# Two attentions in plain float32, two images stacked on the partition halves, in a kernel of attention and experts

### What is the reference?

```python
# x: (8, 256, 64) after the reshape; D = 8, 16 experts, hidden 128
f, g, v = x @ Wf + bf, x @ Wg + bg, x @ Wh + bh            # (8, 256, 8)
s = einsum('bnd,bmd->bnm', g, f)
o = einsum('bnm,bmd->bnd', softmax(s), v) @ Wo + bo
x = gamma * o + x
y = layernorm(x)
x = x + einsum('bnm,bmd->bnd', softmax(y @ y.T / sqrt(64)), y)
z = layernorm(x)
dispatch = top-2 of softmax(z @ gate_w + gate_b), renormalised, as a (token, 16) matrix
h = silu(z @ w1[e]) * (z @ w2[e])                           # all 16 experts
x = x + sum over e of (h @ w3[e]) * dispatch[:, e]
```

### What does the change do?

Both attentions work on plain float32. `xT`, `fs`, `gs` and `yT` hold 256 columns with image 0 on partitions 0 to 63 and image 1 on partitions 64 to 127. Two tiles are transposed by one instruction. Projections use a block-diagonal weight. Scores are matmuls over the 64 rows of one image. Row 0 of each half of `fs` is 1, and the negated row maximum is added to row 0 of `gs`, so that the transposed scores come out shifted. The attended values go to 32-row strips and the output projection sums them. The normalised rows are written with one operation per tile, after the reciprocal root. For the experts, z is split into high and low halves before its transposition. The router logits are one plain float32 matmul. Inputs come in eight transfers instead of four, and biases are issued by GpSimd. The split of the expert weights moves from the step `s` to two later steps.

In the functions of the engines the diff below shows the new lines; the lines that they replace are in the kernel above.

```diff
-    F0, G0, V0, R0, SMALL = 0, P, 2 * P, 2 * P + 16, 2 * P + 16 + E
+    W0, G0 = 3 * D, 3 * D + E
+    PAIR = IPB * C + 2
+    B0, O0 = G0, G0 + 2
...
         SECTIONS = [
-            (WHOLE, ["xT", "f", "g", "v", "s", "rows"]),
-            (HALVES, ["sT", "oT", "o0", "o0_mult", "o0_add", "bn1", "var1", "eps1", "yc", "y"]),
+            (WHOLE, ["xT", "fgv", "s", "rows"]),
+            (HALVES, ["sT", "oT", "o0", "o0_mult", "o0_add", "bn1", "var1", "eps1", "w_early", "y"]),
             (WHOLE, ["yT"]),
-            (HALVES, ["sc", "ctx", "ctx_mult", "ctx_add", "bn2", "var2", "eps2", "zc", "z"]),
+            (HALVES, ["sc", "ctx", "ctx_mult", "ctx_add", "bn2", "var2", "eps2", "w_late", "z", "zhl"]),
             (WHOLE, ["zT"]),
             (HALVES, ["lg", "top", "index"])]
+        def quarter(b, step):
+            if step in ("w_early", "w_late") and b % 2:
+                return b // 2 + (2 if step == "w_late" else 0)
+            return None
...
+                for i in range(IPB):
+                    sp.dma_start(x_sb[:, tiles(b), :].rearrange("p (j i) c -> p i j c", i=IPB)[:, i],
+                                 x_view[:, IPB * b + i]).then_inc(x_in[b], 16)
+            sp.wait_ge(zeroed, 2)
+            sp.dma_start(wo_st[1:1 + D, 1:1 + C], Wo).then_inc(wo_in, 16)
+            sp.dma_start(wo_st[0:1, 1:1 + C], bo.rearrange("(a c) -> a c", a=1)).then_inc(wo_in, 16)
...
+            pool.wait_ge(zeroed, 1)
+            for k, bias in enumerate((bf, bg)):
+                pool.dma_start(bias_row[0:1, k, :].rearrange("a (i n) -> a i n", n=HALF)[:, :, 1:1 + D],
+                              bias.partition_broadcast(IPB).unsqueeze(0)).then_inc(brow_in, 16)
+            pool.dma_start(bias_v[:], bh.partition_broadcast(P)).then_inc(bias_in, 16)
+            pool.dma_start(bias_r[:], gate_b.partition_broadcast(P)).then_inc(bias_in, 16)
+            pool.dma_start(gamma_c[:], gamma.partition_broadcast(P)).then_inc(bias_in, 16)
             def attend(b, step):
+                q = quarter(b, step)
+                if q is not None:
+                    es = slice(4 * q, 4 * q + 4)
+                    pool.wait_ge(w12_hi_ok, q + 1)
                     nc.gpsimd.tensor_tensor(w12_lo[:, es, :], w12[:, es, :], w12_hi[:, es, :].bitcast(F32),
                                             ALU.subtract).then_inc(w12_ok, 1)
...
             def attend(b, step):
                 b0, b1 = bank[2 * b], bank[2 * b + 1]
                 if step == "xT":
                     act.wait_ge(xT_ready, b + 1)
+                    nc.scalar.activation(xT[:, b], b0[:, 0:TOK], ACT.Copy).then_inc(xT_ok, 1)
+                if step == "fgv":
                     act.wait_ge(g_ready, b + 1)
+                    nc.scalar.activation(gs[:, b], b1[:, 0:TOK], ACT.Identity,
+                                         bias=bias_c[:, 1:2]).then_inc(g_ok, 1)
+                q = quarter(b, step)
+                if q is not None:
+                    es = slice(4 * q, 4 * q + 4)
+                    act.wait_ge(w12_in[q], 16 * 4)
                     nc.scalar.activation(w12_hi[:, es, :], w12[:, es, :], ACT.Copy).then_inc(w12_hi_ok, 1)
                 if step == "sT":
+                    for i, src in enumerate((b0, b1)):
                         act.wait_ge(sT_ready[i], b + 1)
                         nc.scalar.activation(probs[:, b, i].rearrange("p m n -> p (m n)"), src[:],
                                              ACT.Exp).then_inc(e0_ok[i], 1)
                 if step == "oT":
                     act.wait_ge(oT_ready, b + 1)
+                    nc.scalar.activation(oT[:, b], b0[:, 0:TOK], ACT.Copy).then_inc(oT_ok, 1)
                 if step == "yT":
                     act.wait_ge(yT_ready, b + 1)
+                    nc.scalar.activation(yT[:, b], b0[:, 0:TOK], ACT.Copy).then_inc(yT_ok, 1)
                 if step == "sc":
                     for i, src in enumerate((b0, b1)):
                         act.wait_ge(sc_ready[i], b + 1)
                         nc.scalar.activation(probs[:, b, i].rearrange("p m n -> p (m n)"), src[:], ACT.Exp,
                                              bias=score_bias[:, 0:1], scale=SCORE_SCALE).then_inc(e1_ok[i], 1)
+                if step == "zhl":
+                    act.wait_ge(z_ok, b + 1)
+                    nc.scalar.activation(split_i(zhl[:, b, :, 0]), all_ln(b), ACT.Copy).then_inc(z_hi_ok, 1)
                 if step == "zT":
                     act.wait_ge(zT_ready, b + 1)
+                    nc.scalar.activation(zs[:, b], b1[:], ACT.Copy).then_inc(zs_ok, 1)
...
+                nc.vector.tensor_copy(bias_c[:], dup[:, B0:B0 + 2])
+                after("wv")
+                for i in range(IPB):
+                    nc.vector.tensor_copy(wfg[rows64(i), :, HALF * i + 1:HALF * i + 1 + D],
+                                          dup[rows64(i), 0:2 * D].rearrange("p (k d) -> p k d", k=2))
+                    nc.vector.tensor_copy(wv[rows64(i), i], dup[rows64(i), 2 * D:3 * D])
+                nc.vector.tensor_copy(wr[:], dup[:, W0:W0 + E]).then_inc(small_ok, 1)
             def attend(b, step):
                 b0, b1 = bank[2 * b], bank[2 * b + 1]
+                if step == "xT" and b == 0:
+                    weights_in()
+                if step == "fgv":
+                    dve.wait_ge(fv_ready, b + 1)
                     if b == 0:
+                        dve.wait_ge(small_ok, 1)
+                        dve.wait_ge(bias_in, 16 * 3)
+                        dve.wait_ge(const_ok, 2)
+                    nc.vector.tensor_scalar(fs[:, b], b0[:, 0:TOK], bias_c[:, 0:1], None, ALU.add)
+                    nc.vector.tensor_tensor(v_sb[:, b, :, 1:1 + D],
+                                            b0[:, TOK:TOK + T * D].rearrange("p (t d) -> p t d", t=T),
+                                            bias_v[:].unsqueeze(1).broadcast_to([P, T, D]),
+                                            ALU.add).then_inc(fv_ok, 1)
                     if b == 0:
+                        dve.wait_ge(wo_in, 16 * 2)
+                        nc.vector.tensor_scalar(wo_st[:, 1:1 + C], wo_st[:, 1:1 + C], gamma_c[0:D + 1, 0:1], None,
+                                                ALU.mult).then_inc(wo_scaled, 1)
                 if step == "s":
                     for i, src in enumerate((b0, b1)):
                         dve.wait_ge(s_ready[i], b + 1)
+                        if b == 0 and i == 0:
+                            after("neg_max")
+                        nc.vector.tensor_reduce(neg_max[:, b, :, HALF * i],
                                                 src[:].rearrange("p (j n) -> p j n", j=JT),
                                                 AX_X, ALU.max, negate=True).then_inc(max_ok[i], 1)
                 if step == "rows":
+                    dve.wait_ge(rows_ready, b + 1)
+                    nc.vector.tensor_tensor(gs[:, b], gs[:, b], b0[:, 0:TOK], ALU.add).then_inc(shift_ok, 1)
+                    if b == 0:
+                        dve.wait_ge(wo_ready, 1)
+                        for i in range(IPB):
+                            c0 = (C + 1) * i
+                            last = nc.vector.tensor_copy(wo_blk[rows64(i), c0:c0 + C + 1], bank[1][rows64(i), i:i + C + 1])
+                        last.then_inc(wo_ok, 1)
                 if step == "o0":
                     dve.wait_ge(o0_ready, b + 1)
+                    did(nc.vector.reciprocal(rden[:, b].rearrange("p (j i) -> p j i", i=IPB), dens(b1)), b, step)
                 if step == "o0_mult":
                     after(b, "o0")
+                    did(nc.vector.tensor_tensor(split_i(tmp[:, b]), sums(b1), split_i(over(rden[:, b], C)),
                                                 ALU.mult), b, step)
                 if step == "o0_add":
                     after(b, "o0_mult")
                 if step == "ctx":
                     dve.wait_ge(ctx_ready, b + 1)
+                    did(nc.vector.reciprocal(rden[:, b].rearrange("p (j i) -> p j i", i=IPB), dens(b0)), b, step)
                 if step == "ctx_mult":
                     after(b, "ctx")
+                    did(nc.vector.tensor_tensor(split_i(tmp[:, b]), sums(b0), split_i(over(rden[:, b], C)),
                                                 ALU.mult), b, step)
                 if step == "ctx_add":
                     after(b, "ctx_mult")
                     prior, done = ("var1", var1_ok) if step == "eps1" else ("var2", var2_ok)
                     after(b, prior)
                     nc.vector.tensor_scalar(var_eps[:, b], mv[:, b, :, 1], LN_EPS, None, ALU.add).then_inc(done, 1)
                 if step in ("y", "z"):
+                    src, ready, done = (t1, rstd1_ok, y_ok) if step == "y" else (t2, rstd2_ok, z_ok)
                     dve.wait_ge(ready, b + 1)
+                    for t in range(T):
+                        last = nc.vector.tensor_scalar(tile_ln(b, t), src[:, b, t], mv[:, b, t, 0:1],
```

(173 more changed lines are left out.)

173 lines of the change are left out of this document (16 added, 157 removed).

### Where does the old version spend its time?

How to read it: one execution, slowest core, us unless ns; L and a number is a source line. 1 busy time by engine, 2 the same in 40 slices (tenths; PEclk the granted TensorE clock), 3 DMA queues, 4 the chain that set the end, 5 groups by cost and what they waited for, 6 DMA issues and landing times.

```text
span 180.9 us, 2453 instructions
## 1 busy us (share of the span) xinstructions
PE 160.3 (89%) x796; PEld 105.3 (58%) x796; DVE 124.0 (69%) x346; ACT 74.7 (41%) x125; POOL 53.5 (30%) x50
## 2 busy tenths in 40 slices
PE   3599999936997297899999999999999999999993
PEld 2358888824996185574545556455556555555553
DVE  6659981897767799657676665666756767676760
ACT  2649763654652023563343433434353342522220
POOL 3000990413004400000253522335222252503730
PEclk9969999995899655599999999999999999999999
DMA  4167800000000000069579506960016940000000
GB/s 118 33 193 202 158 4 0 0 4 2 0 0 0 2 4 0 7 158 209 104 166 197 101 9 166 207 122 1 0 43 162 211 88 2 0 4 29 2 2 29
DMA packets 13953, 12.38 MB, mean 68 GB/s; under 512 B 3636, under 2 KB 9780, under 8 KB 13940
## 3 DMA queue, kind: packets, MB, share of 16 engines
q1 hardware_dynamic: 13620, 12.21, 30.5%
q10 hardware_dynamic: 320, 0.01, 0.1%
HBM read 11.56 MB, written 0.66 MB: 68 GB/s over the span
## 4 chain that ended last, share of the span: by engine, by line
PE 70%; DVE 21%; POOL 5%; DMA 1%; issue 1%; ACT 0%
PE bank L729 67%; DVE neg_max L581 3%; POOL rstd L379 3%; POOL rstd L383 2%; DVE stats L614 2%; PE bank L746 2%; PE bank L848 1%; DVE zs L544 1%; DVE top_i L659 1%; DMA x_sb<-in_x_dram 1%; DVE mv L619 1%; DVE ks L561 1%; DVE ln L634 1%; DVE qs L544 1%; DVE tmp L593 1%
## 5 line engine op out<-in xcount | busy, mean ns | idle before, releaser
L691 DVE TENSOR_TENSOR probs<-sil,bank 128x512 f32<-128x512 f32 x64 | 43.9, 687 | 27.9 <-ACT sil L480 25.3
L480 ACT ACTIVATE sil<-bank 128x512 f32<-128x512 f32 x64 | 38.1, 597 | 56.4 <-PE bank L729 56.4
L729 PE MATMUL bank<-zs,w_hi 128*128 128x512 f32 x128 | 55.6, 435 | 1.6 <-DVE lg L648 1.6
L390 POOL TENSOR_TENSOR acc<-acc,xo 128x512 f32<-128x512 f32 x26 | 33.5, 1290 | 77.6 <-DVE xo L712 77.3
L729 PE MATMUL bank<-zs,w_lo 128*128 128x512 f32 x128 | 52.3, 409 | 0.0
L729 PEld LDWEIGHTS bank<-zs,w_hi 128*128 128x128 f32 x128 | 25.3, 198 | 25.2 <-ACT sil L480 17.0
L729 PE MATMUL bank<-probs,w_sb 128*64 128x512 f32 x128 | 34.0, 616 | 0.0
L729 PEld LDWEIGHTS bank<-zs,w_lo 128*128 128x128 f32 x128 | 25.3, 197 | 4.6
L712 DVE TENSOR_TENSOR xo<-bank,dd 128x512 f32<-128x512 f32 x28 | 19.4, 692 | 5.5 <-PE bank L729 4.7
L374 POOL TENSOR_TENSOR w_lo<-dd,w_hi 128x1024 fp32r<-128x1024 f32 x4 | 9.5, 2396 | 15.4 <-ACT w_hi L431 15.4
L729 PEld LDWEIGHTS bank<-probs,w_sb 128*64 128x64 f32 x128 | 6.7, 135 | 12.4 <-issue 12.4
(11 more groups left out here) (111 smaller groups left out, 183.4 us busy)
## 6 DMA issues: line engine op xcount, KB each, us to landing
dd<-dispatch_rows SPq DMA_DIRECT2D x8, 768.0 KB, 10.6
dd<-in_L_ffn_w_dram SPq DMA_DIRECT2D x16, 128.0 KB, 3.1
dd<-dispatch_rows SPq DMA_DIRECT2D x8, 256.0 KB, 4.1
x_sb<-in_x_dram SPq DMA_DIRECT2D x4, 128.0 KB, 2.4
w_sb<-in_L_ffn_w_dram SPq DMA_DIRECT2D x1, 512.0 KB, 4.9
out_dram<-t SPq DMA_DIRECT2D x8, 64.0 KB, 4.8
dispatch_rows<-dT SPq DMA_DIRECT2D x4, 32.0 KB, 1.8
wo_aug<-in_L_conv_Wo_dram SPq DMA_DIRECT2D x2, 2.0 KB
```

Source lines behind the costliest of these rows:

```text
L390: nc.gpsimd.tensor_tensor(acc[:, b % 2], acc[:, b % 2], xo[:, p % 2, :], ALU.add).then_inc(acc_ok, 1)
L480: nc.scalar.activation(sil[:, e % 2, :], h1_bank[e % 2][:], ACT.Silu).then_inc(sil_ok, 1)
L691: nc.vector.tensor_tensor(hid[:, e % HIDS, :], sil[:, e % 2, :], h2_bank[e % 2][:], ALU.mult).then_inc(hid_ok, 1)
L729: return nc.tensor.matmul(out_, lhsT, rhs, start=start, stop=stop)
```

### How fast was the old version?

| | |
|---|---|
| median of 3 runs | 182.99 us (182.75 to 183.31) |
| span of the profiled execution | 180.9 us |
| mean granted TensorE clock | 0.922 |
| PE busy | 160.3 us, 89% of the span |
| DVE busy | 124.0 us, 69% |
| ACT busy | 74.7 us, 41% |
| POOL busy | 53.5 us, 30% |
| chain that ended last, by engine | PE 70%, DVE 21%, POOL 5% |
| first expert matmul starts | 69.07 us |

### What did the forecast say?

A chain over PE, DVE, ACT and POOL before the experts was taken as the bound, expert stage unchanged. 3.2 + 0.6 + 1.0 + 0.9 - 0.5 + 1.0 - 1.0 = 5.2 us off 182.99 gave 177.8 us, range 173.8 to 181.8.

### Faster or slower?

The edit cost 13.0% of the run time.

The changed kernel takes 206.92 us (206.06 to 209.03, 4 runs) against 182.99 us, a ratio of 1.130 with a 95% interval of 1.122 to 1.139. It is slower by about 24 us.

A forecast was written before the change was run, and what follows sets the result against it.

The forecast's parts named there:

- the layer norm's wait for GpSimd: Layer norm, both halves, twice: the wait was said to remain, with no saving or cost in the sum.
- the copies' cost: Split of z before its transposition: with the single router sum, forecast to save 1.0 us net.
- the front: Projections' start to first maximum: about 7 us for 10.2 us, 3.2 us less; a 256-column projection about 0.27 to 0.54 us.
- later inputs: Start of the chain: x in 256-byte pieces and biases issued by GpSimd, about 1.0 us later.
- the end: Ahead of the experts: the z split and the single router sum save 1.0 us net.
- The row maxima: First attention, on DVE: forecast to keep their 4.79 us.
- From the last one to the shifted scores: Behind the row maxima: one add of 256 columns replaces ACT's high half and DVE's low half, 0.6 us less.
- From the scores to the output projection: Attention of a half, all but about 1 us of 7.02 us: four wide output projections for eight save 1.0 us.
- From the last normalised row to the second attention's scores: Ahead of the second attention: one 0.38 us ACT copy instead of high and low halves saves 0.9 us.
- Those scores: Second attention's scores: run where the clock is low and may lose 0.5 us.
- The rival named: Projections and scores: 56 matmuls cost 0.3 us more each, 8.4 us net, ending near 186 us; slower given 0.09.

The follow-up runs named there:

- all three edits: Changed kernel with expert weight splits back in step s, z's split moved ahead of zT, and the two-operation normalisation: 186.86 us, ratio 1.021 to the kernel before.

### Why was the prediction wrong?

The prediction was 177.8 us with a range up to 181.8 us, faster at 0.88. The kernel takes 206.92 us. The main cause is the order of steps that came with the change, in two places, and not the plain float32 scores. With both orders and the old two-operation normalisation put back, and all the plain float32 kept, the kernel took 186.86 us, 20 of the 24 us less.

**Missed: GpSimd's subtraction of the expert weights blocks VectorE's normalisation.** The prediction said that the layer norm's wait for GpSimd remains and gave the moved weight split no term. The split now starts as the second reciprocal root ends, when VectorE is to normalise. One of each eight VectorE operations, 0.31 us otherwise, takes up to 2.39 us, four times over, while GpSimd's 2.4 us subtraction runs. The move alone, made in the kernel before, took it from 183.92 to 192.45 us, 8.5 us, four times the 2.13 us that one product of 256 columns is longer beside the subtraction (2.56 us) than ahead of it (0.43 us). With the split put back in the changed kernel it took 196.99 us, 9.9 us less, of which the operations themselves account for 8.1 us (four times 4.00 - 1.97 us). The Trainium skill, "SBUF — State Buffer", section "Who interferes with whom", says that a VectorE instruction with two SBUF inputs contends with a GpSimd instruction that reads SBUF, that `tensor_scalar` can contend through its two-port modes, and that the later of the two blocks fully. The measured 2.56 us against 0.43 us and the 2.39 us of `tensor_scalar` agree.

**Missed: ScalarE's order.** The split of z of blocks 0 and 1 stands in ScalarE's list ahead of the second half's exponentials, and waits for VectorE. The prediction looked at the copies' cost only. ScalarE starts those exponentials at 70.22 us, though their score matmuls end near 63.5 us, and TensorE idles 7.46 us. With the split of z moved behind both halves the kernel took 197.52 us, 9.4 us less. The wait costs twice: behind it the context matmuls of the second half took 7.09 us and the router 6.84 us at a granted clock of 0.50, and with the split moved 3.79 us at 1.00 and 3.87 us at 0.93.

**Left out: the form of the normalisation.** The prediction gave no term to four operations of 64 columns in place of a subtraction, which ran beside GpSimd's reciprocal roots, and one product. With the weight split back in its place, it takes 2.97 us in that kernel from the variances to the first half's last normalised row, and 2.65 us in the kernel before, 0.3 us a half and 1.2 us in all. This is read from the traces and was not run by itself in that place.

**Wrong in sign: the front.** The prediction took 3.2 us off between the projections' start and the first maximum (about 7 us for 10.2 us), and 1.0 us on for later inputs. Projections start at 12.68 us instead of 8.88 us: x comes in eight transfers issued 0.6 us apart, the last at 5.5 us (before 2.2 us), and the last transposition waits until 9.82 us. Up to the first maximum it then takes 12.64 us, and 8.38 us in the best of the other profiles. Two 256-column projections take 2.05 us, about 1.0 us each, where the prediction had at most 0.54 us for one. In the run with the weight split back, the same four records take 2.05 us at first and 1.11 us from 16.37 us on, 0.55 us each. So the term holds at the fast rate, and the changed kernel's profile has them all at the slow one. The weight loads tell the same, 0.33 us until about 27 us and 0.19 us behind it, though the page's granted clock reads 1.00 there. Before, that clock read 0.50 from 10 to 12 us and 1.00 from 13 us. Together the first shifted scores are 6.45 us late. Of this the late start is 3.80 us. The rest varies with the rate: they are 1.4 us late in the run with the weight split back and 3.1 us late in the one with all three edits. No run changed the transfers of x alone, so their share is read from the trace only.

**Wrong in sign: the end.** z's split and the router were to save 1.0 us net. From the last normalised row to the first expert matmul it now takes 9.3 us (86.28 to 95.58), before 6.0 us. The router's plain float32 matmuls load each tile twice, 32 loads in 6.84 us, where 16 took 3.59 us, both at a granted clock of 0.50. With fp32r halves they took 3.58 us again, but that kernel's 187.24 us beside 186.86 us shows no gain in the time.

**Near right: the steps between.** The row maxima kept their cost (4.97 us for 4.86 us). From the last one to the shifted scores it takes 0.75 us instead of 1.14 us (0.6 us less was forecast). From the scores to the output projection a half takes 5.15 us instead of 6.05 us (1.0 us less was forecast). From the last normalised row to the second attention's scores it is 0.67 us instead of 1.47 us (0.9 us). Those scores, up to their context's start, take 3.71 us instead of 3.15 us (0.5 us more was forecast). These sum to little beside what was missed.

**The rival named was not the main cause.** It was that plain float32 matmuls with 64 rows do not overlap and run at the low clock, for 186 us. With the three edits all of them remain, and the kernel is about 4 us above the kernel before (0.2 to 7.6 us by the interval), which also holds the late front and the router. Eight took 2.00 us at the fast rate, about what two-by-two overlap of matmuls of 0.54 us gives (8 x 0.54 / 2 = 2.2 us). The low clock it had in part right: the first eight of the second attention took 3.79 us at 0.50. How the last 4 us divide stays open.

### What carries over to other kernels?

When a change moves work to an engine's idle time, look at which operations of other engines run in that time, GpSimd beside VectorE above all, and whether the place is on the chain. When steps of one half are moved ahead of the next half, read each in-order engine's list: a short copy that waits for a late producer holds everything behind it, and what TensorE idles there it can pay again in matmuls at the lower clock. An arithmetic saving of tenths of a microsecond a step is settled only after both.

### What did the runs show of the hardware that was not expected?

- A VectorE product of 256 columns took 2.56 us beside a GpSimd subtraction and 0.43 us without it. GpSimd's own 2.35 us did not change (2.40 us elsewhere).
- GpSimd is slowed too, a little. Its reciprocal root takes 1.00 us alone and 1.26 to 1.30 us where VectorE subtracts beside it (one of each two). In the changed kernel, which has no such subtraction, all eight take 1.00 to 1.04 us. From the kernel with both orders and the two-operation normalisation put back:

```profile
L407 POOL TENSOR_TENSOR rstd<-var_eps,pow_half x4: 1002/1132/1300, 36.5 to 43.7; 128x4 f32<-128x4 f32 x4
```

- Four operations of 64 columns with two per-partition scalars take 0.31 us each, 0.25 us apart (1.97 / 8), so a block of 256 costs 1.0 us where one product of 256 columns costs 0.43 us (the two subtractions of a half take 0.76 us more, beside GpSimd's reciprocal roots).
- The rate of TensorE in the first 30 us changes at another time in each profile. The projections run at the slow rate until 16 us in one kernel and through 23 us in another whose TensorE code there is the same, with a granted clock of 1.00 on record in both.
- The same 32 context matmuls took 3.79 us at a granted clock of 1.00 and 7.09 us at 0.50, after TensorE had idled 7.46 us.
